# Shift rows of a two-layer attention kernel made per half unit, second scores six slots behind the first instead of ten

## The chip, the cores and the metric

The kernel runs on one core of one Trainium2 chip. The metric is the device time of one execution in microseconds (us), as the median of several runs. The core has five engines that run side by side, each through its own list of instructions in order: TensorE (PE, with its weight loads PEld), VectorE (DVE), ScalarE (ACT), GpSimd (POOL) and SyncE (SP), which here does nothing but wait and issue DMAs. They meet only at semaphores.

## The reference

Two layers, each a cross attention with 16 heads of 16 columns and then a mixture of experts. 8 batches, 256 queries and 256 keys of each, 256 columns, all float32:

```python
x = x + tanh(g_xattn[0]) * L0_xattn(layernorm(x), ctx)   # softmax(q k^T / 4) v, then proj
x = x + tanh(g_ffn[0])   * L0_ffn(layernorm(x))          # 8 experts dense, 4 chosen by groups, one shared
x = x + tanh(g_xattn[1]) * L1_xattn(layernorm(x), ctx)   # scores clipped to +-10000, softmax, v, Wo
x = x + tanh(g_ffn[1])   * L1_ffn(layernorm(x))          # 8 experts, top 2, 1024 hidden columns
```

## The kernel before

The attention work is cut into 16 **units**: unit u is batch u % 8 of layer u // 8. A unit has 8 **pairs** of heads. The program up to the last experts is laid out in **slots**: unit u begins at slot `base(u)` = 18 + 8u, and `make_plan` writes, in half slots (2 per slot), at which place each other step stands. Every engine walks through the slots and issues its part of the steps in that order; the order is fixed when the program is built, and nothing is reordered later. SP takes the steps of half slots 2g-3 and 2g-2 in its turn g.

What happens to a unit:

- `ctx`, `kprod`, `qprod`: keys and queries are made some slots ahead, split into a high and a low part, stored to DRAM (`qk`, lines 515 to 529) and loaded again as stacks of 48 rows (`stack_k`, line 542, and `stack_q`, line 555: six DMAs of 128 KB each). The stacks of unit u+1 are in the plan at half slot 2 base(u+1) - 10, which is 2 base(u) + 6.
- Slot `base(u)` + p: `scores_by_query` (line 744) computes the scores of pair p with the queries on the partitions, and `maxima` (line 1356, DVE) takes the maximum of each row. PE may write the next pair's scores when the maxima of this one are taken.
- After pair 7 `shifts` (lines 1363 to 1370, DVE) negates the 32 columns of maxima and splits them; in slot `base(u)` + 8 `shift_turn` transposes them on PE (line 751), ACT copies them out (line 1143), and SP's `place_shift` puts them as rows 48 and 49 of each side into `stack_q` (line 563, four DMAs of 8 KB); in layer 1 a bound for the clip also goes to DRAM (line 566) and comes back per pair as `lower` (line 574).
- Slot `base(u)` + LAG + p, with LAG = 10: `scores_by_key` (line 765) computes the scores again with the keys on the partitions; the two added rows subtract the maximum. For p = 0 it waits until all four DMAs of `place_shift` have landed (`shift_in`). ACT takes the exponential (line 1154), in layer 1 DVE clips it (line 1381), and every second slot `weigh_values` (line 783) multiplies with the values.
- Half slots counted from `base(u)` + LAG + 1 (`e` in the plan): the sums are taken out, turned and divided, `attn_turn` and `project` close the unit. The experts of layer 0 (`gate_up`, `down0`), the steps that finish a batch and those that begin the last experts follow from there.

In slots without enough work PE gets products of the identity (`stay_busy`, line 661). When all slots are done, the last experts run alone on PE with nothing of the attention left.

Of the kernel before, what the change touches and what calls it, by code (L numbers as in the profile page):

```python
# [12 lines left out]
F32 = mybir.dt.float32  # L13
# [8 lines left out]
P = 128  # L22
# [29 lines left out]
CROWS = CTX // 2  # L52

UNITS = 2 * NB
LAG = 10
LEAD = 18
SETS = 3
N0 = E0 + 1
EXPERTS0_STEP = 20
# [45 lines left out]
def make_plan():  # L105

    at = defaultdict(list)
    for u in range(UNITS):
        g = 2 * base(u)
        at[g - 34].append(("load", u))  # L110
        if u == 0:
            for i, stage in enumerate(FIRST):
                at[g - 30 + i].append(stage)
        else:
            at[g - 28].append(("ctx", u))
            at[g - 25].append(("kprod", u))
            at[g - 23].append(("stats", ("query", u)))
            at[g - 21].append(("normal", ("query", u)))
            at[g - 19].append(("turn", ("query", u)))
            at[g - 16 if u > 1 else g - 18].append(("qprod", u))  # L120
            at[g - 10].append(("stack_keys", u))
            at[g - 10].append(("stack_queries", u))
        at[g + 13].append(("vprod", u))
        at[g + 16].insert(0, ("shift_turn", u))
        e = g + 2 * LAG + 2
        at[e + 9].append(("take", 2 * u))
        at[e + 11].append(("turn_values", 2 * u))
        at[e + 17].append(("take", 2 * u + 1))
        at[e + 19].append(("turn_values", 2 * u + 1))
        at[e + 21].append(("attn_turn", u))  # L130
        at[e + 23].append(("project", u))
# [21 lines left out]
            at[e + 7 + EXPERTS0_STEP * n // N0].append(("gate_up", N0 * b + n))  # L153
            at[e + 12 + EXPERTS0_STEP * n // N0].append(("down0", N0 * b + n))
    g = 2 * base(UNITS - 1)
    at[g - 20].append(("load_alternative", 0))
    at[g - 13].append(("any_nan", 0))
    at[g - 11].append(("spread_nan", 0))
    for b in range(NB):
        g = 2 * base(UNITS - 1) - 9 + FINISH_STEP * b  # L160
        if b >= KEPT_FROM:
            g = max(g, 2 * base(NB + b) + 2 * LAG + 26)
        if b < KEPT_FROM:
            at[g - 9].append(("reload", b))
# [63 lines left out]
def share_banks():  # L228

    bank_of, uses = {}, []  # L230
    for g in sorted(PLAN):
        for stage, n in PLAN[g]:
            if stage in ("load", "stack_keys", "stack_queries", "stats", "scale_queries", "gates", "normal", "take", "groups0", "ranks0", "weights0", "any_nan",
                         "reload", "load_expert", "load_alternative", "pick_z", "soft1", "count1", "weights1", "sums", "early_places", "blocks", "tables") or (stage == "ctx" and layer_of(n)):
                continue
            i = len(uses)
            bank_of[stage, n] = (i % 3, bank_release(*uses[i - 3]) if i >= 3 else None)
            uses.append((stage, n))
    return bank_of

# [4 lines left out]
def build(nc, a, out):  # L245
# [12 lines left out]
    lower_dram = nc.dram_tensor("lower", (NB, H * TT, P), F32).ap()  # L258
# [57 lines left out]
    rowmax = [sba(f"rowmax{i}", [P, 2, PAIRS, TT]) for i in range(2)]  # L316
    shift = sba("shift", [P, 3, H * TT])
    shiftT = sba("shiftT", [3 * H * TT, P])
# [114 lines left out]
    def _(sp):  # L433
# [120 lines left out]
                    o = HALF * side + blk * HD  # L554
                    sp.dma_start(stack_q[i][o:o + HD, :, :].bitcast(F32), src[side]).then_inc(q_in[i], 16)

        def place_shift(u):
            l, b = layer_of(u), batch_of(u)
            sp.wait_ge(sem.shiftT_ready, u + 1)
            for side in range(2):  # L560
                for part in range(2):
                    row, src = HALF * side + FULL + part, (2 * part + side) * PAIRS * TT
                    sp.dma_start(stack_q[u % SETS][row:row + 1, :, :].bitcast(F32).rearrange("o a (t q) -> o (a t) q", t=TT),
                                 shiftT[src:src + PAIRS * TT, :]).then_inc(sem.shift_in, 16)
            if l:
                sp.dma_start(lower_dram[b], shiftT[2 * H * TT:3 * H * TT, :]).then_inc(sem.lower_out, 16)

        def load_lower(u, p):
            b = batch_of(u)
            j = PAIRS * b + p  # L570
            if j >= 3:
                sp.wait_ge(sem.clip_done, j - 2)
            sp.wait_ge(sem.lower_out, 16 * (b + 1))
            sp.dma_start(lower[j % 3][:, :, :], lower_dram[b].rearrange("(h a t) q -> a h (t q)", h=2, t=TT)[p]
                         .partition_broadcast(P)).then_inc(lower_in[j % 3], 16)

        def store_alternative(_):
# [73 lines left out]
    def _(pe):  # L651
# [93 lines left out]
                                   start=True, stop=True)  # L745
            mm.then_inc(sem.qk1_done, 1)

        def shift_turn(u):
            bank = open_bank("shift_turn", u)
            pe.wait_ge(sem.shift_ready, 2 * (u + 1))  # L750
            pe.transpose(bank[0:3 * H * TT, 0:P], shift[:, :, :].rearrange("p j r -> p (j r)"),
                         ident[:, :]).then_inc(sem.shift_turned, 1)
# [283 lines left out]
    def _(ac):  # L1036
# [97 lines left out]
        def shift_turn(u):  # L1134
            if u:
                ac.wait_ge(sem.shift_in, 64 * u)
            if u > NB:
                ac.wait_ge(sem.lower_out, 16 * (u - NB))
            bank, bounds = banks[BANK_OF["shift_turn", u][0]], slice(2 * H * TT, 3 * H * TT)
            ac.wait_ge(sem.shift_turned, u + 1)  # L1140
            if layer_of(u):
                ac.activation(shiftT[bounds, :], bank[bounds, 0:P], ACT.Exp)
            ac.activation(shiftT[0:2 * H * TT, :], bank[0:2 * H * TT, 0:P], ACT.Copy).then_inc(sem.shiftT_ready, 1)

        def gates(_):
            ac.wait_ge(sem.gates_in, 32)
# [146 lines left out]
    def _(dv):  # L1293
# [56 lines left out]

        def maxima(u, p):
            i = PAIRS * u + p
            if p == 0 and u >= 2:
                dv.wait_ge(sem.shift_ready, 2 * (u - 1))
            dv.wait_ge(sem.qk1_done, i + 1)
            dv.tensor_reduce(rowmax[u % 2][:, :, p, :], by_query[:, :, :].rearrange("p h (t s) -> p h t s", t=TT),  # L1356
                             AX, ALU.max).then_inc(sem.max_done, 1)

        def shifts(u):
            flat = rowmax[u % 2][:, :, :, :].rearrange("p h a t -> p (h a t)")  # L1360
            dv.wait_ge(sem.max_done, PAIRS * (u + 1))
            if layer_of(u):
                dv.tensor_scalar(flat, flat, CLAMP, -CLAMP, ALU.min, ALU.max).then_inc(sem.shift_chain, 1)
                dv.wait_ge(sem.shift_chain, u + 1 + batch_of(u))
            if u:
                dv.wait_ge(sem.shift_turned, u)
            dv.tensor_scalar(shift[:, 0, :].bitcast(F32R), flat, -1.0, None, ALU.mult).then_inc(sem.shift_chain, 1)
            dv.tensor_scalar(shift[:, 2, :], flat, -1.0, -CLAMP, ALU.mult, ALU.add).then_inc(sem.shift_ready, 1)
            dv.wait_ge(sem.shift_chain, u + 1 + (batch_of(u) + 1 if layer_of(u) else 0))
# [381 lines left out]
        for g in range(SLOTS_IN_ALL):  # L1751
# [228 lines left out]
```

## Time and profile before

| | |
|---|---|
| median of 3 runs | 981.97 us (979.93 to 985.99) |
| the profiled execution | 984.66 us, its span 982.9 us |
| PE busy | 901.4 us, 92% of the span |
| DVE busy | 745.5 us, 76% |
| ACT busy | 470.7 us, 48% |
| slots with first scores only | 10, from 35.3 to 61.8 us |
| slots with second scores only | 10, from 635.9 to 671 us |
| last experts | from 719.0 us to the end |

The span reaches from the first to the last instruction; the 1.8 us beside it are outside of what the profiler records. A profile is of one execution. The busy time of PE is modelled from its instructions, so a row that says PE is busy at a low clock counts the slower products as longer ones. DMAs are listed by the time at which SP issues them, and apart from that by the time from the issue to the landing.

### The profile page before, as it was taken

What the parts mean: (1) busy time and instruction counts of PE and PEld (TensorE: products, weight loads), DVE (VectorE), ACT (ScalarE), POOL (GpSimd) and SP (SyncE); (2) the same over time, 40 slices, a digit from 0 to 9 for tenths busy, and PEclk for the clock granted to TensorE, in tenths of its full rate; (3) what the DMA queues carried; (4) which work ended last, traced back from release to release, by engine and by line L of the source; (5) the groups of instructions that cost most, each with busy time, mean ns of one, the idle gap of its engine ahead of it and who ended that gap; (6) DMA issues with size and microseconds to landing.
All of it is one profiled execution on the core that took longest, in us unless ns stands there. A gap on an engine that the chain in (4) does not pass through costs nothing.

```text
span 982.9 us, 18417 instructions
## 1 busy us (share of the span) xinstructions
PE 901.4 (92%) x6561; PEld 742.7 (76%) x6561; DVE 745.5 (76%) x1520; ACT 470.7 (48%) x835; POOL 244.3 (25%) x381
## 2 busy tenths in 40 slices
PE   6788999999999998999988778999899999999995
PEld 5666777777767776777756555667799999999995
DVE  4755667777675768888897888978869888787783
ACT  2135635354534443344434444443356666666773
POOL 7021112020201000020101112323135556543322
PEclk9799999999999999999999975669899999999998
DMA  6777886065062436374555874342377777777772
GB/s 166 161 149 144 188 199 126 24 102 109 21 97 52 67 82 105 81 148 98 130 109 129 175 202 103 95 117 67 124 260 226 215 215 217 219 220 219 236 250 39
DMA packets 128523, 139.69 MB, mean 142 GB/s; under 512 B 12336, under 2 KB 121160, under 8 KB 128304
## 3 DMA queue, kind: packets, MB, share of 16 engines
q1 hardware_dynamic: 119296, 127.59, 51.9%
q0 software_dynamic: 7488, 10.39, 5.0%
q8 instruction: 53, 0.87, 0.4%
q10 hardware_dynamic: 1648, 0.53, 0.2%
q14 instruction: 38, 0.31, 0.1%
HBM read 108.50 MB, written 29.44 MB: 140 GB/s over the span
## 4 chain that ended last, share of the span: by engine, by line
PE 66%; DVE 18%; issue 5%; ACT 3%; POOL 3%; DMA 3%; SPq 1%; POOLq 0%; DVEq 0%; ACTq 0%
PE bank L1016 11%; PE bank L841 9%; PE by_query L1000 7%; PE by_key L1000 7%; PE bank L851 5%; DVE rowmax L1356 4%; PE value_bank L783 4%; PE by_query L744 3%; PE bank L687 3%; DVE probs L1381 3%; PE bank L730 3%; PE bank L810 2%; PE by_key L765 2%; PE bank L696 2%; DMA lower<-lower 2%
## 5 line engine op out<-in xcount | busy, mean ns | idle before, releaser
L1154 ACT ACTIVATE probs<-by_key 128x1024 f32<-128x1024 f32 x128 | 130.5, 1020 | 99.5 <-PE by_key L765 98.9
L1356 DVE TENSOR_REDUCE rowmax<-by_query 128x4 f32<-128x1024 f32 x128 | 155.4, 1214 | 21.2 <-PE by_query L744 21.1
L1897 POOL TENSOR_SCALAR rstd<-moments 128x2 f32<-128x2 f32 x32 | 10.5, 327 | 497.0 <-DVE moments L1315 496.9
L1957 POOL DMA_INDIRECT out_x<-x,token_i x39 | 65.1, 1668 | 127.3 <-ACT x L1262 93.6
L744 PE MATMUL by_query<-stack_k,stack_q 48*128 48x256 f32 x512 | 68.5, 348 | 22.1 <-DVE rowmax L1356 21.6
L1016 PE MATMUL bank<-w_lo,h_hi 128*128 128x256 f32 x312 | 88.4, 283 | 0.0
L1016 PE MATMUL bank<-w_hi,h_hi 128*128 128x256 f32 x312 | 88.4, 283 | 0.0
L1016 PE MATMUL bank<-w_hi,h_lo 128*128 128x256 f32 x312 | 88.3, 283 | 0.0
L744 PEld LDWEIGHTS by_query<-stack_k,stack_q 48*128 48x128 f32 x512 | 41.1, 198 | 59.7 <-DVE rowmax L1356 32.6
L783 PE MATMUL value_bank<-probs,values 128*32 128x256 f32 x1024 | 76.2, 419 | 10.4 <-DVE probs L1381 10.3
L1381 DVE SCALAR_TENSOR_TENSOR probs<-probs,lower 128x1024 f32<-128x1024 f32 x64 | 77.9, 1218 | 7.3 <-DMA lower<-lower 7.3
L851 PE MATMUL bank<-w_down,hidden 128*128 128x256 f32 x288 | 79.5, 399 | 3.7 <-DVE summed L1419 1.8
L841 PE MATMUL bank<-xnT,w_gate 128*128 128x256 f32 x288 | 78.9, 397 | 3.0 <-DVE lo L1347 2.4
L1187 ACT ACTIVATE act_gate<-bank 128x256 f32<-128x256 f32 x72 | 27.5, 382 | 103.7 <-PE bank L841 103.7
L841 PE MATMUL bank<-xnT,w_up 128*128 128x256 f32 x288 | 75.0, 383 | 0.0
L1514 DVE SCALAR_TENSOR_TENSOR x<-bank,expert_cols,x 128x256 f32<-128x256 f32 x144 | 62.4, 474 | 14.1 <-PE bank L851 14.1
L1944 POOL DMA_INDIRECT xs_in<-rows,token_i x39 | 62.5, 1602 | 32.0 <-DVE token_i L1782 20.4
L1786 DVE TENSOR_TENSOR w_lo<-w,w_hi 128x2048 fp32r<-128x2048 f32 x23 | 52.7, 2292 | 15.9 <-ACT w_hi L1225 15.6
L841 PEld LDWEIGHTS bank<-xnT,w_gate 128*128 128x128 f32 x288 | 52.8, 194 | 15.5 <-DVE lo L1347 3.4
L851 PEld LDWEIGHTS bank<-w_down,hidden 128*128 128x128 f32 x288 | 50.3, 191 | 16.8 <-issue 3.7
L841 PEld LDWEIGHTS bank<-xnT,w_up 128*128 128x128 f32 x288 | 55.6, 193 | 7.8
L1496 DVE SCALAR_TENSOR_TENSOR act_t<-act_gate,bank 128x256 f32<-128x256 f32 x72 | 30.1, 417 | 40.8 <-ACT act_gate L1187 40.3
(267 smaller groups left out, 2253.9 us busy)
## 6 DMA issues: line engine op xcount, KB each, us to landing
w<-in_L_ffn_W SPq DMA_DIRECT2D x46, 1024.0 KB, 6.5
lower<-lower SPq DMA_DIRECT2D x64, 256.0 KB, 5.2
stack_k<-qk SPq DMA_DIRECT2D x96, 128.0 KB, 5.0
stack_q<-qk SPq DMA_DIRECT2D x96, 128.0 KB, 6.7
qk<-hi SPq DMA_DIRECT2D x31, 256.0 KB, 2.4
qk<-lo SPq DMA_DIRECT2D x31, 256.0 KB, 2.9
rows<-w_gate SPq DMA_DIRECT2D x8, 264.0 KB, 4.6
x<-in_x SPq DMA_DIRECT2D x8, 256.0 KB, 6.2
```

The lines of the kernel that those rows point to most:

```text
L744: mm = pe.matmul(by_query[:, side, t * S:t * S + S], sq[rows, p, t * P:t * P + P], sk[rows, p, :], start=True, stop=True)
L783: mm = pe.matmul(value_bank[32 * c:32 * c + 32, o:o + S], values[u % 2][:, kt, 4 * j + c, :], probs[(i + c // 2) % 4][:, kt, c % 2, :], st ...
L841: mm = pe.matmul(bank[:, half * S:half * S + S], w[:, k, e, :], turned_of(("ffn0", b))[:, k, :], start=k == 0, stop=k == 1)
L851: mm = pe.matmul(bank[:, t * D:t * D + D], hidden0[i % 6][:, t * P:t * P + P], w_down0[:, e, :], start=True, stop=True)
L1000: mm = pe.matmul(up_bank[pair][:, half * SLOTS:half * SLOTS + SLOTS], wt[:, k, j * P:j * P + P], xt[:, k, :], start=n == 0, stop=n == len( ...
L1016: mm = pe.matmul(bank[:, t * D:t * D + D], ht[:, j, t * P:t * P + P], wt[:, j, :], start=j == 0 and t == 0 and n == 0, stop=j == JH - 1 an ...
L1154: ac.activation(probs[i % 4][:, :, :, :].rearrange("p k h s -> p h k s"), by_key[:, :, :].rearrange("p h (k s) -> p h k s", k=2), ACT.Exp) ...
L1356: dv.tensor_reduce(rowmax[u % 2][:, :, p, :], by_query[:, :, :].rearrange("p h (t s) -> p h t s", t=TT), AX, ALU.max).then_inc(sem.max_don ...
L1381: dv.scalar_tensor_tensor(prob, prob, 1.0, bound, ALU.min, ALU.max).then_inc(sem.clip_done, 1)
L1514: op = dv.scalar_tensor_tensor(xt, bank[:, t * D:t * D + D], expert_cols[b % 2][:, t, e:e + 1], xt, ALU.mult, ALU.add)
L1944: po.indirect_dma_start(xs_in[i % 4][:, t, :], None, xn1_dram[:, :], bass.IndirectOffsetOnAxis(ap=token_i[:, tiles_to(i) + t:tiles_to(i) + ...
L1957: po.indirect_dma_start(out[:, :], bass.IndirectOffsetOnAxis(ap=token_i[:, n:n + 1].bitcast(U32), axis=0), ysb[i % 3][:, t, :], None, comp ...
```

## The change

A unit's maxima are handled in two halves of four pairs (`HP` = 4). `shifts`, `shift_turn` and `place_shift` run twice per unit, on 16 columns or rows each: the first half is turned in slot `base(u)` + 4 and the second in slot `base(u)` + 8. `scores_by_key` waits for the first half at p = 0 and for the second at p = 4. With that, LAG goes from 10 to 6, and everything that is counted from LAG moves four slots forward against the first scores: the ends of the units, the experts of layer 0, the finishing steps. Steps at the end that were counted from the first scores are moved by the same eight half slots (the queries of unit 15, `load_alternative`, `any_nan`, `spread_nan`, the finishing of each batch). The three PSUM banks are dealt from another first one.

```diff
-LAG = 10
+LAG = 6
 LEAD = 18
+HP = PAIRS // 2
+HROWS = H * TT // 2
...
+            early = 8 if u == UNITS - 1 else 0
+            at[g - 23 - early].append(("stats", ("query", u)))
+            at[g - 21 - early].append(("normal", ("query", u)))
+            at[g - 19 - early].append(("turn", ("query", u)))
+            at[g - 16 - early if u > 1 else g - 18].append(("qprod", u))
             at[g - 10].append(("stack_keys", u))
             at[g - 10].append(("stack_queries", u))
         at[g + 13].append(("vprod", u))
-        at[g + 16].insert(0, ("shift_turn", u))
+        for half in range(2):
+            at[g + 8 + 8 * half].insert(0, ("shift_turn", 2 * u + half))
         e = g + 2 * LAG + 2
...
-    at[g - 20].append(("load_alternative", 0))
-    at[g - 13].append(("any_nan", 0))
-    at[g - 11].append(("spread_nan", 0))
+    at[g - 28].append(("load_alternative", 0))
+    at[g - 21].append(("any_nan", 0))
+    at[g - 19].append(("spread_nan", 0))
     for b in range(NB):
-        g = 2 * base(UNITS - 1) - 9 + FINISH_STEP * b
+        g = 2 * base(UNITS - 1) - 17 + FINISH_STEP * b
...
-        def place_shift(u):
+        def place_shift(n):
+            u, half = divmod(n, 2)
             l, b = layer_of(u), batch_of(u)
-            sp.wait_ge(sem.shiftT_ready, u + 1)
+            sp.wait_ge(sem.shiftT_ready, n + 1)
             for side in range(2):
                 for part in range(2):
-                    row, src = HALF * side + FULL + part, (2 * part + side) * PAIRS * TT
-                    sp.dma_start(stack_q[u % SETS][row:row + 1, :, :].bitcast(F32).rearrange("o a (t q) -> o (a t) q", t=TT),
-                                 shiftT[src:src + PAIRS * TT, :]).then_inc(sem.shift_in, 16)
+                    row, src = HALF * side + FULL + part, (2 * part + side) * HP * TT
+                    sp.dma_start(stack_q[u % SETS][row:row + 1, HP * half:HP * half + HP, :].bitcast(F32).rearrange(
+                        "o a (t q) -> o (a t) q", t=TT), shiftT[src:src + HP * TT, :]).then_inc(sem.shift_in, 16)
             if l:
-                sp.dma_start(lower_dram[b], shiftT[2 * H * TT:3 * H * TT, :]).then_inc(sem.lower_out, 16)
+                sp.dma_start(lower_dram[b, half], shiftT[2 * HROWS:3 * HROWS, :]).then_inc(sem.lower_out, 16)
...
         def scores_by_key(u, p):
             i, sq, sk = PAIRS * u + p, stack_q[u % SETS], stack_k[u % SETS]
-            if p == 0:
-                pe.wait_ge(sem.shift_in, 64 * (u + 1))
+            if p % HP == 0:
+                pe.wait_ge(sem.shift_in, 64 * (2 * u + p // HP + 1))
...
             v, q = divmod(g - base(0), PAIRS)
             if 0 <= v < UNITS:
                 maxima(v, q)
-                if q == PAIRS - 1:
-                    shifts(v)
+                if q % HP == HP - 1:
+                    shifts((PAIRS * v + q) // HP)
```

SP's list in the slots of unit 0, before (the numbers in the names tell the buffer: `stack_q0` is unit 0's, `stack_k1` and `stack_q1` unit 1's, `hi0` and `lo0` the keys of unit 2):

```order
L486 DMA ctx_t<-ctxT2 96x2x256
L542 DMA stack_k1<-qk_0 16x8x256 x6
L555 DMA stack_q1<-qk_0 16x8x256 x6
L515 DMA qk_0<-hi0 128x2x256
L518 DMA qk_0<-lo0 128x2x256
L435 DMA x<-in_x 128x2x256
L440 DMA ctx_tok0<-in_ctx_768 128x2x192
L504 DMA hidden0_2<-in_L0_ffn_gate_w 8x256
L505 DMA corr<-in_L0_ffn_correction_bias 128x8
L563 DMA stack_q0<-shiftT 1x16x128 x4
```

The same stretch of SP's list after:

```order
L490 DMA ctx_t<-ctxT2 96x2x256
L546 DMA stack_k1<-qk_0 16x8x256 x6
L559 DMA stack_q1<-qk_0 16x8x256 x6
L519 DMA qk_0<-hi0 128x2x256
L522 DMA qk_0<-lo0 128x2x256
L568 DMA stack_q0<-shiftT 1x8x128 x4
L439 DMA x<-in_x 128x2x256
L444 DMA ctx_tok0<-in_ctx_768 128x2x192
L508 DMA hidden0_2<-in_L0_ffn_gate_w 8x256
L509 DMA corr<-in_L0_ffn_correction_bias 128x8
L568 DMA stack_q0<-shiftT 1x8x128 x4
```

The first half of unit 0's rows now stands right behind the twelve stack loads of unit 1 and the two stores of unit 2's keys; the second half stands where the whole stood.

PE's list from unit 0's seventh first scores on (the `by_key<-ident` rows are `stay_busy`), before:

```order
L744 MATMUL by_query<-stack_k0,stack_q0 128x256 x4
L696 MATMUL bank2<-wkv0,ctxT0 128x256 x4
L721 MATMUL bank0<-ident,xn0 128x128 x4
L661 MATMUL by_key<-ident 128x128 x2
L744 MATMUL by_query<-stack_k0,stack_q0 128x256 x4
L661 MATMUL by_key<-ident 128x128 x5
L744 MATMUL by_query<-stack_k1,stack_q1 128x256 x4
L751 MATMUL bank1<-ident,shift 96x128
L730 MATMUL bank2<-xnT0,wq0 128x256 x4
```

PE's list from the same scores on, after:

```order
L750 MATMUL by_query<-stack_k0,stack_q0 128x256 x4
L667 MATMUL by_key<-ident 128x128 x2
L771 MATMUL by_key<-stack_q0,stack_k0 128x256 x4
L702 MATMUL bank2<-wkv0,ctxT0 128x256 x4
L727 MATMUL bank0<-ident,xn0 128x128 x4
L750 MATMUL by_query<-stack_k0,stack_q0 128x256 x4
L667 MATMUL by_key<-ident 128x128 x2
L771 MATMUL by_key<-stack_q0,stack_k0 128x256 x4
L750 MATMUL by_query<-stack_k1,stack_q1 128x256 x4
```

The first of unit 0's second scores (`by_key<-stack_q0,stack_k0`) comes right behind its seventh first scores; before, it came four slots later, in the third slot of unit 1.

SP's list in the slots of unit 2, after (`stack_q2` is unit 2's, `stack_k0` and `stack_q0` are unit 3's; `w_gate0`, `w_up0` and `w_down0` are experts of layer 0, 128 KB a load):

```order
L546 DMA stack_k0<-qk_0 16x8x256 x6
L559 DMA stack_q0<-qk_0 16x8x256 x6
L474 DMA w_gate0<-in_L0_ffn_Wg 128x2x128
L474 DMA w_up0<-in_L0_ffn_Wu 128x2x128
L476 DMA w_down0<-in_L0_ffn_Wd 128x256
L519 DMA qk_0<-hi0 128x2x256
L522 DMA qk_0<-lo0 128x2x256
L568 DMA stack_q2<-shiftT 1x8x128 x4
```

Six more expert loads stand just ahead of these rows. Before, all nine came behind the stores of the keys, and the four DMAs to `stack_q2` behind them; now nine expert loads, twelve stack loads and two stores are ahead of the first half.

## Rows read from the trace of the kernel before

**Rows 1.** The page: the chain that ended last, by engine; the maxima among the groups

```profile
PE 66%; DVE 18%; issue 5%; ACT 3%; POOL 3%; DMA 3%; SPq 1%; POOLq 0%; DVEq 0%; ACTq 0%
...
L1356 DVE TENSOR_REDUCE rowmax<-by_query 128x4 f32<-128x1024 f32 x128 | 155.4, 1214 | 21.2 <-PE by_query L744 21.1
```

**Rows 2.** Busy time by stretches: us, each engine busy (count), granted clock, DMA share, GB/s

```profile
50.30:61.80 11.50, 9.97 (x65) 8.11 (x66) 6.09 (x9) 3.28 (x7) 2.46 (x7) 1.00 0.72 156
590.00:633.00 43.00, 38.72 (x213) 26.75 (x211) 38.23 (x94) 17.69 (x30) 13.23 (x28) 0.56 0.42 108
633.00:672.70 39.70, 37.59 (x299) 26.73 (x297) 31.08 (x88) 19.50 (x31) 13.24 (x22) 0.79 0.43 113
```

**Rows 3.** Timeline of PE: start us, us busy, engine, line, operation, tiles, count

```profile
50.31 0.50 PE L744 MATMUL by_query<-stack_k,stack_q 48*128 48x256 f32 x4 [1.02 <-DVE rowmax L1356]
...
61.80 0.50 PE L744 MATMUL by_query<-stack_k,stack_q 48*128 48x256 f32 x4 [0.92 <-DVE rowmax L1356]
```

**Rows 4.** Timeline of SP in unit 0: issues of DMAs and their time on SP

```profile
42.70 0.33 SPq L486 DMA_DIRECT2D ctx_t<-ctxT  x1
43.13 2.79 SPq L542 DMA_DIRECT2D stack_k<-qk  x6
46.01 2.74 SPq L555 DMA_DIRECT2D stack_q<-qk  x6
...
49.27 0.47 SPq L518 DMA_DIRECT2D qk<-lo  x1
...
57.23 2.83 SPq L563 DMA_DIRECT2D stack_q<-shiftT  x4
```

**Rows 5.** Line 563, the shift rows to stack_q, over the whole program

```profile
L563 SPq DMA_DIRECT2D stack_q<-shiftT x64: 503/589/1413, 57.2 to 641.3; - x64
...
DMA to landing us min/median/max: 1.8/2.2/4.3
```

**Rows 6.** Line 518, keys stored behind stack loads: issues at 49.27, 72.6, 95.1, 554.5

```profile
DMA to landing us min/median/max: 7.1/7.1/7.1
...
L518 SPq DMA_DIRECT2D qk<-lo x1: 467/467/467, 72.6 to 72.6; - x1
...
DMA to landing us min/median/max: 6.5/6.5/6.5
...
L518 SPq DMA_DIRECT2D qk<-lo x1: 468/468/468, 95.1 to 95.1; - x1
...
DMA to landing us min/median/max: 7.7/7.7/7.7
...
L518 SPq DMA_DIRECT2D qk<-lo x1: 467/467/467, 554.5 to 554.5; - x1
...
DMA to landing us min/median/max: 9.2/9.2/9.2
```

**Rows 7.** Timeline of PE: seventh first scores of units 1, 2, 13, 14

```profile
72.27 0.51 PE L744 MATMUL by_query<-stack_k,stack_q 48*128 48x256 f32 x4
...
96.64 0.50 PE L744 MATMUL by_query<-stack_k,stack_q 48*128 48x256 f32 x4 [1.13 <-DVE rowmax L1356]
...
556.62 0.50 PE L744 MATMUL by_query<-stack_k,stack_q 48*128 48x256 f32 x4
...
585.77 0.79 PE L744 MATMUL by_query<-stack_k,stack_q 48*128 48x256 f32 x4
```

**Rows 8.** Line 555, last two of unit 15's stack loads

```profile
L555 SPq DMA_DIRECT2D stack_q<-qk x2: 434/448/461, 582.8 to 583.3; - x2
...
DMA to landing us min/median/max: 7.1/7.8/8.6
```

**Rows 9.** Timeline of DVE: first and last of the shifts of unit 15

```profile
634.97 0.18 DVE L1363 TENSOR_SCALAR rowmax<-rowmax 128x32 f32<-128x32 f32 x1
...
635.42 0.19 DVE L1370 SCALAR_TENSOR_TENSOR shift<-rowmax,shift 128x32 fp32r<-128x32 f32 x1
```

**Rows 10.** Waits of the DMA queue: line, releaser, us in total, times, longest

```profile
SPq L537 <- PE by_key L765: 2.0, 2, 1.1
```

More of the change, by code:

```diff
@@ L116, in make_plan @@
             at[g - 25].append(("kprod", u))
[L117 to L120, printed above, removed]
+            early = 8 if u == UNITS - 1 else 0
[3 more added lines that the diff above has]
+            at[g - 16 - early if u > 1 else g - 18].append(("qprod", u))
             at[g - 10].append(("stack_keys", u))
@@ L236, in share_banks @@
             i = len(uses)
-            bank_of[stage, n] = (i % 3, bank_release(*uses[i - 3]) if i >= 3 else None)
+            bank_of[stage, n] = ((i + 2) % 3, bank_release(*uses[i - 3]) if i >= 3 else None)
             uses.append((stage, n))
@@ L257, in build @@
     qk_dram = [nc.dram_tensor(f"qk_{l}", (NB, 4, D, S), F32).ap() for l in range(2)]
-    lower_dram = nc.dram_tensor("lower", (NB, H * TT, P), F32).ap()
+    lower_dram = nc.dram_tensor("lower", (NB, 2, HROWS, P), F32).ap()
     ctxT_dram = nc.dram_tensor("ctx_t", (NB, 2, CROWS, S), F32).ap()
@@ L315, in build @@
     split = [(sba(f"hi{i}", [P, KC, S], F32R), sba(f"lo{i}", [P, KC, S], F32R)) for i in range(2)]
-    rowmax = [sba(f"rowmax{i}", [P, 2, PAIRS, TT]) for i in range(2)]
-    shift = sba("shift", [P, 3, H * TT])
-    shiftT = sba("shiftT", [3 * H * TT, P])
+    rowmax = [sba(f"rowmax{i}", [P, 2, HP, TT]) for i in range(4)]
+    shift = sba("shift", [P, 3, HROWS])
+    shiftT = sba("shiftT", [3 * HROWS, P])
     lower = [sba(f"lower{i}", [P, 2, S]) for i in range(3)]
@@ L572, in load_lower @@
                 sp.wait_ge(sem.clip_done, j - 2)
-            sp.wait_ge(sem.lower_out, 16 * (b + 1))
-            sp.dma_start(lower[j % 3][:, :, :], lower_dram[b].rearrange("(h a t) q -> a h (t q)", h=2, t=TT)[p]
+            half, pair = divmod(p, HP)
+            sp.wait_ge(sem.lower_out, 16 * (2 * b + half + 1))
+            sp.dma_start(lower[j % 3][:, :, :], lower_dram[b, half].rearrange("(h a t) q -> a h (t q)", h=2, t=TT)[pair]
                          .partition_broadcast(P)).then_inc(lower_in[j % 3], 16)
@@ L746, in scores_by_query, with shift_turn @@
             mm.then_inc(sem.qk1_done, 1)
[L748 to L751, printed above, removed]
+        def shift_turn(n):
+            bank = open_bank("shift_turn", n)
+            pe.wait_ge(sem.shift_ready, 2 * (n + 1))
+            pe.transpose(bank[0:3 * HROWS, 0:P], shift[:, :, :].rearrange("p j r -> p (j r)"),
                          ident[:, :]).then_inc(sem.shift_turned, 1)
@@ L1132, in turn, with shift_turn @@
                           ACT.Copy).then_inc(sem.xnT_ready, 1)
[L1134 to L1141, printed above, removed]
+        def shift_turn(n):
+            if n:
+                ac.wait_ge(sem.shift_in, 64 * n)
+            if n > 2 * NB:
+                ac.wait_ge(sem.lower_out, 16 * (n - 2 * NB))
+            bank, bounds = banks[BANK_OF["shift_turn", n][0]], slice(2 * HROWS, 3 * HROWS)
+            ac.wait_ge(sem.shift_turned, n + 1)
+            if n >= 2 * NB:
                 ac.activation(shiftT[bounds, :], bank[bounds, 0:P], ACT.Exp)
-            ac.activation(shiftT[0:2 * H * TT, :], bank[0:2 * H * TT, 0:P], ACT.Copy).then_inc(sem.shiftT_ready, 1)
+            ac.activation(shiftT[0:2 * HROWS, :], bank[0:2 * HROWS, 0:P], ACT.Copy).then_inc(sem.shiftT_ready, 1)
         def gates(_):
@@ L1352, in maxima, with shifts @@
             i = PAIRS * u + p
-            if p == 0 and u >= 2:
-                dv.wait_ge(sem.shift_ready, 2 * (u - 1))
+            half, pair = divmod(p, HP)
+            if pair == 0 and u >= 2:
+                dv.wait_ge(sem.shift_ready, 2 * (2 * (u - 2) + half + 1))
             dv.wait_ge(sem.qk1_done, i + 1)
-            dv.tensor_reduce(rowmax[u % 2][:, :, p, :], by_query[:, :, :].rearrange("p h (t s) -> p h t s", t=TT),
+            dv.tensor_reduce(rowmax[(2 * u + half) % 4][:, :, pair, :], by_query[:, :, :].rearrange("p h (t s) -> p h t s", t=TT),
                              AX, ALU.max).then_inc(sem.max_done, 1)
[L1359 to L1362, printed above, removed]
+        def shifts(n):
+            flat = rowmax[n % 4][:, :, :, :].rearrange("p h a t -> p (h a t)")
+            done = n + max(n - 2 * NB, 0)
+            dv.wait_ge(sem.max_done, HP * (n + 1))
+            if n >= 2 * NB:
                 dv.tensor_scalar(flat, flat, CLAMP, -CLAMP, ALU.min, ALU.max).then_inc(sem.shift_chain, 1)
-                dv.wait_ge(sem.shift_chain, u + 1 + batch_of(u))
-            if u:
-                dv.wait_ge(sem.shift_turned, u)
+                done += 1
+                dv.wait_ge(sem.shift_chain, done)
+            if n:
+                dv.wait_ge(sem.shift_turned, n)
             dv.tensor_scalar(shift[:, 0, :].bitcast(F32R), flat, -1.0, None, ALU.mult).then_inc(sem.shift_chain, 1)
             dv.tensor_scalar(shift[:, 2, :], flat, -1.0, -CLAMP, ALU.mult, ALU.add).then_inc(sem.shift_ready, 1)
-            dv.wait_ge(sem.shift_chain, u + 1 + (batch_of(u) + 1 if layer_of(u) else 0))
+            dv.wait_ge(sem.shift_chain, done + 1)
             dv.scalar_tensor_tensor(shift[:, 1, :].bitcast(F32R), flat, -1.0, shift[:, 0, :], ALU.mult,
```

## The prediction

> **What bounds the kernel now.** I read the page first, then the stretches, then the queue of SP beside the timeline of PE. The chain that ended last is PE for 66% and DVE for 18%; idle time of PE is therefore mostly lost time [rows 1]. The stretches tell where PE has room. Slots 24 to 27, the last four in which only first scores run, hold 9.97 us of PE work in 11.5 us, and part of it is identity products that only fill. At the end PE and DVE are both 80 to 95% busy, at granted clocks of 0.56 and 0.79 [rows 2]. A clock of 0.56 is a mixture of the two levels, 2.4 and 1.2 GHz.
>
> SP's timeline shows what the change has to pass. From 42.7 us on SP issues, without a pause, the context of unit 2, the twelve stack loads of unit 1 and the keys of unit 2, and it is through at 49.74 [rows 4]. The last of these, the low part of the keys, lands 7.1 us after its issue, at 56.4, and behind the same burst in later units 6.5 to 9.2 us after it [rows 6]. The shift rows now go out when nothing is queued, at 57.23, and land after 1.8 to 2.2 us in most cases [rows 4, 5]. So the queue of SP's DMAs runs in order and is about 7 us deep in the middle of a unit, and empty at its end.
>
> **The change, part by part.** The sum is made against the profiled execution, 984.66 us, which is 2.7 us over the median of 981.97; differences are then put on the median.
>
> *Four slots fewer.* The program loses four slots in which only first scores run, at the front, and four with only second scores, at the back; four slots with both take their place. At the front, second scores begin behind the first scores of slot 24 instead of 28, that is 61.80 - 50.31 = 11.5 us earlier [rows 3]. The work that was alone there has to fit in beside second scores later; since 16 slots with both then hold two units' preparation as before, I count the whole 11.5 as gain.
>
> *The back.* Between the end of layer 0's experts and the last exponential, four more first scores and half a unit's preparation stand where only second scores stood. On DVE these are four maxima of 1.2 us [rows 1] and one split of a product, about as long as most of a maximum, 5.8 us together. DVE is 38.23 of 43.0 busy there, then 31.08 of 39.7 [rows 2]; between nothing (it fits in the 13 us of gaps) and 5.8, I take 4, because the first of the two stretches is the nearer one.
>
> *Twice as many small steps.* Sixteen more groups of shifts on DVE; unit 15's takes from 634.97 to 635.61, 0.64 us, with 32 columns [rows 9]. Halves cost between half as much each (then nothing is added) and as much as the whole: 16 x 0.64 = 10 us at the most. Sixteen transposes of 0.3 us add at the most 3 on PE, where they overlap with their neighbours. I take 4 of 0 to 13, since most of it lies beside PE's work. ACT's copies of 0.27 us are covered by its idle half. SP's four or five more DMAs per unit are in the next term.
>
> *The first half's place in SP's queue.* This decides. In the plan the stack loads of unit u+1 stand at half slot 2 base(u) + 6, the keys of unit u+2 at + 7, and the first half of unit u's rows at + 8. SP works in order, so the four new DMAs come behind the whole burst. PE wants them in slot base(u) + 6, right after that slot's first scores, and PE too works in order: behind the wait stand the values' and queries' products and all later first scores, on which DVE waits, and DVE's splits, on which SP waits. They cannot land before the store ahead of them. The second half stands where the whole stood and has the same two slots.
>
> For each unit, what PE wants from the trace of before against the landing of the store ahead:
> - Unit 0: wanted at 50.75 (first scores at 50.31 and 0.44 of issue); landing 49.27 + 7.1 = 56.4. Wait 5.6 us [rows 3, 4, 6].
> - Unit 1: wanted at 72.7; landing 72.6 + 6.5 = 79.1. Wait 6.4 [rows 6, 7].
> - Unit 2: wanted at 97.0; landing 95.1 + 7.7 = 102.8, 5.8 later [rows 6, 7]. Nine expert loads are now ahead of it as well. Twelve loads of 128 KB and two stores of 256 KB took 13.3 us from 43.13 to 56.4, 0.83 per 128 KB [rows 4, 6], so the nine cost at the most 7.5 and at the least nothing (if they drain beside others); I take the middle, 3.7. Wait 9.5.
> - Units 3, 10, 11 and 12: the same reading gives 1.3 to 2.2 us each, 6.5 in all. Units 4 to 9 have slots long enough, and unit 15 no burst: nothing.
> - Unit 13: wanted at 557.0; landing 554.5 + 9.2 = 563.7, 6.7 later [rows 6, 7]. `load_alternative`, 1 MB, now is ahead of it: at the most 6.6 at the rate above, at the least nothing, taken 3.3. Wait 10.
> - Unit 14: wanted at 586.1; unit 15's last stack load lands at 583.3 + 8.6 = 591.9. Wait 5.8 [rows 7, 8].
>
> Together 43.8 us of PE waiting. How much of it is on the path? All of it, if nobody else was late; half, if DVE uses the waits to catch up, above all in units 13 and 14. I take two thirds, 29, by PE's share of the chain [rows 1].
>
> The steps moved by hand (unit 15's queries, the NaN flag, the finishing) keep their distance to the second scores and to the end of layer 0's experts, so they cost nothing of themselves; uncovered they would show as DVE waiting for unit 15's sums. The other first bank costs nothing.
>
> Sum: -11.5 + 4 + 4 + 29 = +25.5 us: 1010 against the profiled 984.66, and **1008 us** against the median.
>
> **The rivals.**
>
> *The small transfers do not stand in line.* If the four DMAs land as from an empty queue, only their issue counts: the last lands 4.1 us after the first is issued (2.83 of issue less the last 0.6, and 1.9) [rows 4, 5]. Unit 0 then waits until 49.7 + 4.1 = 53.8, 3.1 us; units 1, 2, 13 and 14 wait 4.5, 7.2, 2.6 and 1.8 in the same way; 19 in all, 13 of it on the path. Time: 982 - 11.5 + 8 + 13 = 991. Against it: in unit 0 every landing of the burst keeps the order of issue, and the small stores behind it come 7 us late. The Trainium skill speaks for it in part: its page "DMA: Bandwidth & Descriptors", section "Queues, rings and completion order", says that descriptors are consumed in ring order on each DMA engine, but that completion is not first in, first out per issuing engine, so that a DMA on fewer engines may be complete before an earlier wide one. By that the time would be near this 991; the trace has the order of the rings and not the overtaking, 7.1 against 1.8 us.
>
> *The stack loads move forward too* (the faster side). They wait for the second scores of unit u-2, which now end four slots earlier; if that is what holds them back, the burst is over before the first half comes, and no unit waits. Then 982 - 11.5 + 8 = 978.5, down to 970.5 without the extra steps. Against it: SP waited for those scores 2.0 us in the whole run [rows 10]; the burst is held by the context and, in layer 1, by the clip, which keep their slots.
>
> *The waits cost the clock as well* (worse). In the light units 13 and 14 PE has gaps, and behind them the granted clock is 0.56 for 43 us with 38.72 us of PE work; at full speed this would be 38.72 x 0.56 = 21.7 us of work, 17 more than needed [rows 2]. If a wait of 6 to 10 us throws the front into such a stretch once, where PE has no room, the time is 1008 + 17 = 1025; with all waits on the path and the upper ends of the small terms it is 982 - 11.5 + 5.8 + 13 + 43.8 = 1033. The point from which it decides is the clock behind unit 0's wait.
>
> That the change does not do what it says is excluded by the order of the lists.
>
> **How the numbers follow.** The forecast (996 to 1020) gets 0.5, the clock and the full waits (1020 to 1040) 0.17, no standing in line (986 to 996) 0.15, the stack loads ahead (968 to 986) 0.18. The range leaves out the lower half of the last and the top of the second: 975 to 1034. One per cent, 9.8 us, is about what a measurement of this kernel tells from no change. Under 972: 0.08, a third of the faster rival and a little. From 972 to 992: 0.22, the rest of it and most of the 991. Above: 0.70.
>
> **What would show it.** In the changed profile PE should sit idle 5 to 6 us before the first of unit 0's second scores, released by the DMA to `stack_q`, and again in units 1, 2, 13 and 14; those DMAs should land 5 us and more after their issue, the second halves after about 2. Second scores of unit 0 should begin near 57 us and not at 51. If waits on that DMA sum to less than 10 us, the queue step is wrong; if they sum to 40 and the time is still near 980, then the path went elsewhere, and two thirds is wrong. If the time between slots 28 and 40 grows without such waits, the 11.5 is what I misread.

## The result, and the profile after

The changed kernel takes 1020.6 us (median of 4 runs, 1018.54 to 1030.58) against 982.5 before; the ratio is 1.0395, with a 95% interval of 1.0357 to 1.0434. It is 38 us slower. The profiled execution has a span of 1020.9 us.

The page of the kernel after: span, busy time of PE, the chain that ended last by engine and by line, and the groups of the maxima and of the second scores (busy us, mean ns, idle time before them and what ended it).

```profile
span 1020.9 us, 18623 instructions
...
PE 906.8 (89%) x6549; PEld 745.1 (73%) x6549; DVE 755.0 (74%) x1576; ACT 476.8 (47%) x859; POOL 248.0 (24%) x381
...
PE 64%; DVE 12%; SPq 7%; DMA 6%; issue 5%; ACT 3%; POOL 2%; POOLq 0%; DVEq 0%; ACTq 0%
PE bank L1022 11%; PE bank L847 10%; PE by_query L1006 7%; PE by_key L1006 6%; DMA stack_q<-shiftT 5%; PE bank L857 5%; PE bank L702 4%; PE value_bank L789 3%; PE by_query L750 3%; DVE rowmax L1363 3%; PE bank L736 2%; PE by_key L771 2%; PE bank L816 2%; SPq L559 2%; SPq L546 2%
...
L1363 DVE TENSOR_REDUCE rowmax<-by_query 128x4 f32<-128x1024 f32 x128 | 155.5, 1215 | 36.1 <-PE by_query L750 36.0
...
L771 PE MATMUL by_key<-stack_q,stack_k 64*128 64x256 f32 x512 | 57.6, 305 | 26.4 <-DMA stack_q<-shiftT 26.4
...
L771 PEld LDWEIGHTS by_key<-stack_q,stack_k 64*128 64x128 f32 x512 | 42.9, 203 | 30.5 <-DMA stack_q<-shiftT 28.0
```

In the chain [rows 1] DMA has 6% and SP's queue 7% in place of 3% and 1%, and `stack_q<-shiftT`, which did not show, has 5% alone. PE has 906.8 us of work in place of 901.4; the rest of the 38 us is idle. Line 771 is the second scores: 26.4 us of PE's idle time ahead of them ended with the shift rows' DMA, where before there was none. (PE and PEld name the same waits, seen at the product and at its weight load; they are not to be added.)

All DMAs of the shift rows (line 568) and who waited for them, in us and times; line 667 is the identity product, with which a second score begins while little work is there:

```profile
L568 SPq DMA_DIRECT2D stack_q<-shiftT x128: 634/635/1397, 50.0 to 692.5; - x128
...
  PEld by_key L771: 28.0, 7
  PE by_key L771: 26.4, 7
  PEld by_key L667: 7.8, 2
  PE by_key L667: 7.4, 2
```

So PE waited 26.4 + 7.4 = 33.8 us, in nine waits. The view has no landing of these DMAs after, but the wait's end tells it. SP in the slots of unit 0, issue and time on SP:

```profile
42.88 0.33 SPq L490 DMA_DIRECT2D ctx_t<-ctxT  x1
43.31 2.79 SPq L546 DMA_DIRECT2D stack_k<-qk  x6
46.19 2.75 SPq L559 DMA_DIRECT2D stack_q<-qk  x6
...
49.46 0.47 SPq L522 DMA_DIRECT2D qk<-lo  x1
49.97 2.87 SPq L568 DMA_DIRECT2D stack_q<-shiftT  x4
```

It is the burst of [rows 4], 0.2 us later, and now the first half's four DMAs follow it at 49.97. PE at the same place:

```profile
50.49 0.50 PE L750 MATMUL by_query<-stack_k,stack_q 48*128 48x256 f32 x4 [1.02 <-DVE rowmax L1363]
58.04 1.22 PE L667 MATMUL by_key<-ident 128*128 128x128 f32 x4 [7.05 <-DMA stack_q<-shiftT]
59.19 0.80 PE L771 MATMUL by_key<-stack_q,stack_k 64*128 64x256 f32 x4
59.92 2.77 PE L702 MATMUL bank<-wkv,ctxT 128*128 128x256 f32 x8
```

The seventh first scores stand at 50.49, and stood at 50.31 before [rows 3]. What follows waits 7.05 us, until 58.04, 8.1 us after the first of the four DMAs was issued and 5.2 after the end of the last issue; with nothing queued such a DMA landed 1.8 to 2.2 us after its issue in most cases [rows 5]. Then look at the durations: four identity products take 1.22 us and the eight products of line 702 take 2.77, which take 0.71 and 1.99 us where the clock stays at 1.00 (the rows under "The clock" below). Unit 1 is the same once more:

```profile
84.45 0.50 PE L750 MATMUL by_query<-stack_k,stack_q 48*128 48x256 f32 x4 [0.38 <-DVE rowmax L1363]
90.96 0.80 PE L771 MATMUL by_key<-stack_q,stack_k 64*128 64x256 f32 x4 [6.00 <-DMA stack_q<-shiftT]
91.68 3.78 PE L702 MATMUL bank<-wkv,ctxT 128*128 128x256 f32 x8
```

Were the rows late because of what stood ahead of them? The landing of the store issued just ahead of them, in units 0 and 1:

```profile
L522 SPq DMA_DIRECT2D qk<-lo x1: 467/467/467, 49.5 to 49.5; - x1
...
DMA to landing us min/median/max: 7.6/7.6/7.6
...
L522 SPq DMA_DIRECT2D qk<-lo x1: 467/467/467, 84.3 to 84.3; - x1
...
DMA to landing us min/median/max: 6.1/6.1/6.1
```

The stores landed at 57.0 and 90.4, and PE's waits ended at 58.04 and 90.96. In units 2, 9, 11, 12 and 13 the wait ended 0.1 to 0.9 us behind the landing of the store ahead, and in unit 14 it ended 0.4 us before that of the stack load ahead. So the rows came when what was issued ahead of them was through, as the prediction had it.

Stretches behind the waits of units 0, 1 and 13 (columns as in [rows 2]):

```profile
58.00:75.00 17.00, 15.34 (x101) 11.02 (x101) 6.13 (x9) 7.08 (x10) 0.00 (x0) 0.90 0.10 34
91.00:105.00 14.00, 12.84 (x98) 9.19 (x98) 5.56 (x11) 7.46 (x11) 0.00 (x0) 0.83 0.10 34
605.00:640.00 35.00, 26.66 (x182) 18.46 (x183) 27.79 (x63) 15.19 (x24) 10.91 (x21) 0.70 0.61 132
```

The granted clock is 0.90 and 0.83 behind the first two, where the kernel before had 1.00 up to 61.8 [rows 2].

Along the program, the first exponential of a unit is early by 3.4 us in unit 0, and late by 5.1 in unit 1, 14.6 in unit 2, 15 to 24 in units 3 to 12, 31.4 in unit 13, 33.2 in unit 14 and 38.0 at the last exponential, and the same 38.0 at the end of the span. The loss is made at the waits of units 0, 1, 2 and 13 (in unit 0 it eats most of what four slots less bring there), in smaller steps between, and at the end.

### The profile page after: what moved, and what is told of

It reads as the page before. It is cut to its first block, busy times and chain, and to the rows that moved or that the text cites. A ratio compares the mean times of both kernels' runs of the same rounds, so it can differ in the third digit from the quotient of the medians.

```text
span 1020.9 us, 18623 instructions
## 1 busy us (share of the span) xinstructions
PE 906.8 (89%) x6549; PEld 745.1 (73%) x6549; DVE 755.0 (74%) x1576; ACT 476.8 (47%) x859; POOL 248.0 (24%) x381
## 3 DMA queue, kind: packets, MB, share of 16 engines
q10 hardware_dynamic: 1648, 0.53, 0.2%
## 4 chain that ended last, share of the span: by engine, by line
PE 64%; DVE 12%; SPq 7%; DMA 6%; issue 5%; ACT 3%; POOL 2%; POOLq 0%; DVEq 0%; ACTq 0%
PE bank L1022 11%; PE bank L847 10%; PE by_query L1006 7%; PE by_key L1006 6%; DMA stack_q<-shiftT 5%; PE bank L857 5%; PE bank L702 4%; PE value_bank L789 3%; PE by_query L750 3%; DVE rowmax L1363 3%; PE bank L736 2%; PE by_key L771 2%; PE bank L816 2%; SPq L559 2%; SPq L546 2%
## 5 line engine op out<-in xcount | busy, mean ns | idle before, releaser
L1906 POOL TENSOR_SCALAR rstd<-moments 128x2 f32<-128x2 f32 x32 | 10.5, 327 | 519.2 <-DVE moments L1321 519.1
L1966 POOL DMA_INDIRECT out_x<-x,token_i x39 | 69.7, 1786 | 123.9 <-ACT x L1268 95.0
L771 PE MATMUL by_key<-stack_q,stack_k 64*128 64x256 f32 x512 | 57.6, 305 | 26.4 <-DMA stack_q<-shiftT 26.4
L750 PEld LDWEIGHTS by_query<-stack_k,stack_q 48*128 48x128 f32 x512 | 40.6, 195 | 55.4 <-DVE rowmax L1363 27.5
L789 PE MATMUL value_bank<-probs,values 128*32 128x256 f32 x1024 | 73.2, 404 | 7.8 <-DVE probs L1390 7.8
L1523 DVE SCALAR_TENSOR_TENSOR x<-bank,expert_cols,x 128x256 f32<-128x256 f32 x144 | 62.5, 475 | 10.5 <-PE bank L857 10.0
L771 PEld LDWEIGHTS by_key<-stack_q,stack_k 64*128 64x128 f32 x512 | 42.9, 203 | 30.5 <-DMA stack_q<-shiftT 28.0
```

The lines of the kernel that those rows point to most:

```text
L750: mm = pe.matmul(by_query[:, side, t * S:t * S + S], sq[rows, p, t * P:t * P + P], sk[rows, p, :], start=True, stop=True)
L771: mm = pe.matmul(by_key[:, side, kt * S:kt * S + S], sk[rows, p, kt * P:kt * P + P], sq[rows, p, :], start=True, stop=True)
L789: mm = pe.matmul(value_bank[32 * c:32 * c + 32, o:o + S], values[u % 2][:, kt, 4 * j + c, :], probs[(i + c // 2) % 4][:, kt, c % 2, :], st ...
L1523: op = dv.scalar_tensor_tensor(xt, bank[:, t * D:t * D + D], expert_cols[b % 2][:, t, e:e + 1], xt, ALU.mult, ALU.add)
L1966: po.indirect_dma_start(out[:, :], bass.IndirectOffsetOnAxis(ap=token_i[:, n:n + 1].bitcast(U32), axis=0), ysb[i % 3][:, t, :], None, comp ...
```

## The experiments

The theory is the prediction's: the first half's rows stand behind the next unit's stack loads, PE waits for them in order, and the waits are the loss. The rivals are the doubled small steps, the nearness of the second scores to the first (too little slack for ACT and DVE), and PE's clock. Each ratio is to the kernel before on the same chip; the runs are from several chips, so differences between kernels are taken from the ratios (0.1% is 1 us). Remarks behind # in the cuts of code are the text's.

**Another queue.** ACT issues the first halves itself.

```diff
+            if n % 2 == 0:        # in ACT's shift_turn, behind its copy
+                ac.wait_ge(sem.shiftT_ready, n + 1)
...
+                        ac.dma_start(stack_q[u % SETS][row:row + 1, HP * half:HP * half + HP, :]...
```

> As the changed kernel (six slots, halves), but the four DMAs of every first half are issued by ACT on its own queue, right behind its copy; second halves stay with SP. Queue theory (first halves wait in line behind the stack loads on SP's queue): PE's waits for the shift rows fall from 34 us to under 8, and the time from 1021 to 985 to 1000, some us of it kept by ACT's issues. Rival, the doubled small steps cost the time: waits fall but the time stays at 1012 or more. Rival, six slots are too near for the chain of ACT and DVE: stays at 1012 or more.

1026.4 us, ratio 1.0428 (1.0375 to 1.0481): no better. ACT's timeline in unit 0, its DMAs in all, and the row of PE that waited:

```profile
44.95 3.22 ACTq L1158 DMA_DIRECT2D stack_q<-shiftT  x4
50.24 1.09 ACT L1122 ACTIVATE xn<-x,rstd 128x256 f32<-128x256 f32 x2 [5.33 <-POOL rstd L1925]
```

```profile
L1158 ACTq DMA_DIRECT2D stack_q<-shiftT x64: 627/627/1236, 45.0 to 672.9; - x64
```

```profile
54.97 1.22 PE L669 MATMUL by_key<-ident 128*128 128x128 f32 x4 [5.91 <-DMA stack_q<-shiftT]
```

The four DMAs leave ACT from 44.95 to 48.17, with SP's burst under way, and PE gets its rows at 54.97: 10 us after the first issue and 6.8 after the last, with nothing else from ACT ahead of them. What moved from 49.6 to 54.4 us, by DMA queue (packets, MB, and their time as a share of that of the 16 DMA engines), and the landing of two stack loads that SP issued in the same stretch:

```profile
q1 hardware_dynamic: 938, 0.88, 110.0%
q10 hardware_dynamic: 64, 0.02, 3.5%
...
L559 SPq DMA_DIRECT2D stack_q<-qk x2: 431/432/432, 46.1 to 46.5; - x2
...
DMA to landing us min/median/max: 7.6/7.7/7.7
```

Queue 10 is ACT's: over the run it has 2928 packets here and 1648 in the changed kernel. Up to 49.6 it moved nothing of the four DMAs, and then all of them, between the packets of SP's queue. The two loads that SP issued beside them took 7.6 and 7.7 us to land, and SP's last store of the burst, issued at 47.73, landed at 55.4, behind the rows. So in unit 0 a queue of their own did not let the rows pass what had been issued ahead of them; they came about in their turn by the time of issue. What they stand behind is the burst on the DMA engines, and not SP's queue alone.

The waits fell from 33.8 to 16.2 us, and the time did not. The gain is there at first (unit 2's first exponential is late by 7.7 us in place of 14.6) and gone by unit 6 (21.5, against 20.6). The 64 issues keep ACT for 64 x 0.63 = 40 us in all, and this kernel's page has ACT's queue in the chain that ended last:

```profile
PE 68%; DVE 10%; DMA 6%; issue 5%; ACT 4%; ACTq 3%; POOL 3%; SPq 0%; POOLq 0%; DVEq 0%
```

ACT's queue has 3% of it, some 31 us, where it had 0% in the changed kernel; SP's went from 7% to 0%, and DMA still has 6%. That the issues on ACT took the gain is argued from this, and no run tests it. So the expectation was wrong in both parts. By its words the run even speaks for the two rivals (1012 or more); what decides between them follows.

**Fewer things at a time.** First the halves alone:

```diff
-LAG = 6
+LAG = 10        # and the steps moved by hand back where they were
```

> Only the halves: maxima turned and placed per half unit as in the changed kernel, second scores at ten slots as before, and the hand-moved steps where they were. Queue theory: first halves have six slots, nothing waits for them, 981 to 988. Rival, doubled small steps: 1000 or more, as they are all there.

988.9 us, ratio 1.0068 (1.0037 to 1.0099); PE waits for no shift rows in its trace. The small steps cost 0.4 to 1%, between what either theory said but near the first: they cannot be the 38 us, and neither can SP's 64 additional issues, which are all in this kernel.

```diff
-LAG = 6
+LAG = 8         # and the steps moved by hand by four half slots
```

> Halves with second scores at eight slots, the hand-moved steps at four half slots. Queue theory: the two more slots (4 to 10 us) cover most of the 6 to 10 us that a first half stands in line; waits under 10 us in all, 978 to 992. Rival, small steps: 1005 to 1020. Rival, nearness: about halfway, 1000.

988.3 us, ratio 1.0040 (1.0009 to 1.0071), and PE waits for these rows once, 1.2 us. Between six slots and eight lie 3.6%, 35 us, between eight and ten nothing that the intervals tell. That speaks against a cost of nearness that falls evenly with the slots, and fits a DMA that is late by some 6 us; the kernel without the waits, below, settles it.

**The burst moved.** The stack loads three half slots earlier, and then the keys' part of them eight:

```diff
-            at[g - 10].append(("stack_keys", u))
-            at[g - 10].append(("stack_queries", u))
+            at[g - 13].append(("stack_keys", u))      # second kernel: g - 18
+            at[g - 13].append(("stack_queries", u))
```

> As the changed kernel, but a unit's stack loads stand three half slots earlier in the plan. Queue theory: the burst starts 2 to 4 us earlier where queries are stored in time, so the waits fall from 34 to 12 to 22 us and the time to 1000 to 1010. Rivals (small steps, nearness): no change, 1017 to 1024.

> As the changed kernel, with a unit's key stacks loaded eight half slots earlier and its query stacks three, so that the burst is in two parts. If what a first half stands behind is the whole burst on the DMA engines: waits under 12 us and 992 to 1003, better than the 1008.9 with the whole burst three half slots earlier. If the burst's start decides (queries stored too late anyway): as that, 1005 to 1010.

1008.9 us, ratio 1.0262 (1.0220 to 1.0303), and 998.5 us, ratio 1.0105 (1.0011 to 1.0199). Waits for the rows in the first kernel and in the second (PEld's rows, which also see the ones at line 667):

```profile
  PEld by_key L771: 18.3, 3
...
  PEld by_key L667: 5.2, 2
```

```profile
  PEld by_key L771: 5.3, 4
  PEld by_key L667: 4.8, 2
```

From PEld's 28.0 + 7.8 = 35.8 us of waits to 23.5 to 10.1, and from a loss of 3.95% to 2.62 to 1.05%, which is 39, 26 and 10 us: the time follows the waits, with only the loads moved. Both times are in the ranges expected, and the first kernel's waits a little over theirs; the interval of the second is wide, 9 us to either side.

**The waits removed.** The DMAs of the first halves are left out, with the waits for them.

```diff
-            for side in range(2):
+            for side in range(2 if half else 0):
...
-            if p % HP == 0:
-                pe.wait_ge(sem.shift_in, 64 * (2 * u + p // HP + 1))
+            if p == HP:
+                pe.wait_ge(sem.shift_in, 64 * (u + 1))
```

> As the changed kernel, but the four DMAs of every first half are left out and nobody waits for them (the first four pairs of a unit get no maximum subtracted; everything else of the halves is there). It prices the waits and what the four slots are worth. Queue theory: no wait for shift rows, PE's clock in the front as in the kernel before; the time is that of the halves alone at ten slots (988.9) less the gain of four slots. If the 11.5 us of the prediction are real: 976 to 982. If the four slots are worth nothing, because their work only moves: 986 to 993. Rival, nearness or small steps: over 1000.

987.1 us, ratio 1.0024 (0.9991 to 1.0058). Ratio against ratio, the waits cost 1.0395 - 1.0024 = 3.7%, 36 us, for 33.8 us of waiting. By the two intervals this is 31 to 41 us, and the DMAs themselves are left out too, so the little on top is not shown; but all of the waiting, or nearly, is on the path. The two kernels with moved loads say the same: over this one they lose 23 and 8 us, for 22.3 and 8.7 us of PE's waits. PE in unit 0:

```profile
50.17 0.50 PE L750 MATMUL by_query<-stack_k,stack_q 48*128 48x256 f32 x4 [1.02 <-DVE rowmax L1363]
...
51.25 0.51 PE L771 MATMUL by_key<-stack_q,stack_k 64*128 64x256 f32 x4
51.68 1.99 PE L702 MATMUL bank<-wkv,ctxT 128*128 128x256 f32 x8
```

The second score follows the first at 51.25, and the products behind it run at full speed (1.99 us for eight). The first exponential of unit 0 is 10.5 us earlier than before the change, and those of units 1 to 15 are 3 to 10 us earlier (6.6 in unit 15). Then the gain goes: the last exponential is 0.4 us later than before. The two last stretches of the second scores:

```profile
600.00:639.50 39.50, 32.30 (x223) 22.40 (x221) 38.10 (x102) 17.84 (x32) 14.44 (x29) 0.76 0.35 111
639.50:672.50 33.00, 32.99 (x220) 23.08 (x220) 21.76 (x57) 13.74 (x21) 6.05 (x11) 0.67 0.31 98
```

Against [rows 2], where the last 39.7 us had 31.08 of DVE and 37.59 of PE: here first DVE has 38.10 of 39.5, and then PE 32.99 of 33.0 at a clock of 0.67. The last unit's second scores take 32.0 us from the first exponential to the last, 25.0 before. The first scores and the finishing steps that stood apart now stand together, and in either stretch one of the two engines is nearly full.

The same without rows at ten and at eight slots:

> Halves at ten slots without the DMAs of the first halves (the first four pairs of a unit get no maximum subtracted). Together with the same at eight slots and at six (987.1) it says what slots are worth when nobody waits for rows, and what the halves cost. If the 6 us of the halves at ten slots are DVE's and PE's small steps: 987 to 991 here. If they are SP's additional DMAs: 981 to 985.

> Halves at eight slots without the DMAs of the first halves (the first four pairs of a unit get no maximum subtracted). If slots are worth something when nobody waits: between the ten-slot and the six-slot kernel of the same kind, each two slots some 3 us or more. If the front's gain is given back at the end: all three within 4 us of each other, this one at 984 to 990.

986.4 us, ratio 1.0031 (0.9997 to 1.0064), and 986.9, ratio 1.0044 (1.0015 to 1.0074). Ten, eight and six slots are the same within 2 us when nobody waits for rows. By the intervals a gain of the four slots of more than some 5 us is excluded, and none is seen. What the halves cost is about half there without SP's DMAs (0.31% to 0.68% with them), but the intervals overlap, so this split stays open.

**The clock.** PE runs 22 identity products ahead of the wait in units 0, 1, 2, 13 and 14.

```diff
+            if p == 0 and u in (0, 1, 2, 13, 14):
+                stay_busy(22, by_key[:, 0, :])
```

> As the changed kernel, but ahead of the wait for the first half PE runs 22 identity products (some 6 us) in units 0, 1, 2, 13 and 14. The rows come no earlier. If part of the loss is PE's clock, which falls behind an idle stretch: products behind the waits at full speed and 1003 to 1014. If the clock costs nothing: 1018 to 1026, as the changed kernel or a little more.

1016.6 us, ratio 1.0341 (1.0267 to 1.0415). PE in unit 0, and the first two stretches:

```profile
50.58 5.18 PE L667 MATMUL by_key<-ident 128*128 128x128 f32 x44
57.89 0.71 PE L667 MATMUL by_key<-ident 128*128 128x128 f32 x4 [2.13 <-DMA stack_q<-shiftT]
...
58.97 1.99 PE L702 MATMUL bank<-wkv,ctxT 128*128 128x256 f32 x8
```

```profile
57.50:75.00 17.50, 15.45 (x121) 11.06 (x125) 7.73 (x13) 8.38 (x15) 0.00 (x0) 1.00 0.12 38
91.00:105.00 14.00, 12.83 (x104) 9.33 (x101) 6.49 (x11) 8.14 (x12) 0.00 (x0) 0.88 0.12 40
```

The rows come at the same time (57.89 against 58.04), and the eight products behind them take 1.99 us in place of 2.77, with the clock at 1.00 in place of 0.90. In unit 1 the same products ahead of the wait changed little: PE idled 2.46 us in place of 6.00, and behind that the clock is 0.88 in place of 0.83:

```profile
90.64 0.59 PE L773 MATMUL by_key<-stack_q,stack_k 64*128 64x256 f32 x4 [2.46 <-DMA stack_q<-shiftT]
91.16 3.55 PE L702 MATMUL bank<-wkv,ctxT 128*128 128x256 f32 x8
```

So the mechanism is there in unit 0. The time lies between the two ranges expected, and the difference of the ratios, 0.5% or 5 us, is within the intervals: what the clock costs is small, and is not told from nothing.

**A version without the fault.** Eight slots with the key stacks early:

> Halves at eight slots with the key stacks eight and the query stacks three half slots earlier. If waits for shift rows are what is left at eight slots: 980 to 986, under the 988.3 there. If eight slots wait for nothing already: 986 to 991.

984.7 us, ratio 0.9994 (0.9966 to 1.0021), the same as the kernel before, and as expected if waits were left. But it is 0.5% under, with intervals that overlap little, both the kernel with eight slots, whose one wait was 1.2 us, and the one with eight slots and no first halves' rows at all. So the early loads may gain something besides the waits; they were not tried in the kernel before. No kernel here is faster than the kernel before.

## Why the prediction was right

It said 1008 us, 975 to 1034, slower with 0.70; 1020.6 is in the range and on the side forecast. It is just over the band of the forecast itself (996 to 1020, with 0.5) and in that of the clock and the full waits (0.17); the runs show full waits and little of the clock. Step by step:

- *Four slots, -11.5.* The gain at the front is real: 10.5 us in unit 0 when nobody waits. It does not last.
- *The back, 4 of 0 to 5.8.* Mis-sized, and the bounds with it. Without the rows the kernel with ten slots has 1.0031 and the one with six 1.0024: of the 10.5 us about 1 is left, give or take 5, so the back takes some 10. I counted DVE's additional work against DVE's gaps. The trace shows DVE full first and then PE full at a low clock; a stretch where two engines are full in turn has less room than the gaps of either say.
- *Small steps, 4 of 0 to 13.* 3 us without the rows, 6 to 7 with them, by the kernels at ten slots; inside the bounds. (Sixteen transposes of 0.3 us are 4.8 and not 3, so the upper bound should have been 15.)
- *The waits, 43.8.* 33.8 measured: unit 0 7.05 against 5.6, unit 1 6.0 against 6.4, unit 2 7.2 against 9.5, units 9, 11 and 12 together 6.1 against 6.5 for units 3 and 10 to 12 (units 3 and 10 waited nothing, so the sum is partly luck), unit 13 5.6 against 10, unit 14 1.5 against 5.8. The place and the cause were right; where I added a middle price for further loads ahead (units 2 and 13), the lower end was nearer. Unit 14 waits so little because PE came later, and not because the load landed sooner: its seventh first scores stand 5.8 us behind the issue of the last stack load (636.77 and 630.93) where they stood 2.5 behind it before [rows 7, 8], and the load took 8.5 us to land, 8.6 before.
- *Two thirds of them on the path.* This step failed. PE's share of the chain says how often PE is the late one over the whole run, not what a wait at the head of PE's own list costs: all of it counted, or nearly: 36 us for 33.8 of waits, with 31 as the lower end, where two thirds would be 23. Waits too long and a share too low partly cancel, 29 forecast and 36 measured; that the sum came so near is in this part luck.
- *The sum.* Slots, back and small steps were -11.5 + 4 + 4 = -3.5 and measured +2.4 (the ratio 1.0024); the waits were 29 and measured 36. Those two differences, 6 and 7 us, are the 13 by which the time lies over the forecast.
- *The rivals.* That small transfers do not stand in line was wrong, more so than the text said: from ACT, too, the rows came 10 us after the first issue. The Trainium skill, "DMA: Bandwidth & Descriptors", section "Queues, rings and completion order", says that each DMA engine turns between the rings that have work, packet by packet. The trace agrees in part: the packets of ACT's queue moved between SP's, but the first only some 4.7 us after the first issue, and the rows did not pass what was issued ahead (unit 0). The same section says that the write of a semaphore lands only after every earlier write of its DMA engine, across its queues. That can be no more than a small part of the delay here: the packets themselves moved as late as 49.6 to 54.4 us, and PE's wait ended at 54.97. Why they moved so late stays open. That the stack loads move forward with the second scores is excluded by the waits. The clock rival is right in kind in unit 0, and its size is not told from nothing.

## What to carry to other kernels

In seven of the waits named above the rows came 0.1 to 1.0 us behind the landing of the last big transfer ahead of them, and in the eighth 0.4 us before it. So, for an estimate, take that landing as the earliest time at which a small transfer can be counted on, from another queue too unless a trace shows otherwise, and count a wait for it at the head of the busiest engine's list in full. A chain that was long enough before may only have been so because its place in the order was quiet. And slots taken out of a pipeline's head and tail are a gain only if the stretches into which their work moves have room on every engine; compare the sum of the work, not the number of slots.

## What was not expected

- Four DMAs of 4 KB each on ACT's otherwise empty queue took 10 us from the first issue to the last landing, and 6.8 from the end of the last issue, while SP's burst of 2 MB ran (twelve loads of 128 KB and two stores of 256 KB); behind the burst on SP's queue it was 8.1 and 5.2. The transfers of 128 KB that SP issued beside them took as long (7.6 and 7.7).
- An idle stretch of 6 to 7 us on PE in the front is followed by slower products (eight of them 2.77 us in unit 0 and 3.78 in unit 1, in place of 1.99) and a granted clock of 0.83 to 0.90 over 14 to 17 us; with identity products in most of the idle time the clock stayed at 1.00 behind unit 0, but was 0.88 behind unit 1.
- SP's issue of a shift DMA takes no less for half the rows: 635 ns in the median against 589 [rows 5].
